# Self-attention of a fused transformer layer in 64-row pairs of heads, with its first half's maxima taken in the last cross-attention unit

**Profiler page.** How to read it: one execution, slowest core, us unless ns; L and a number is a source line. 1 busy time by engine, 2 the same in 40 slices (tenths; PEclk the granted TensorE clock), 3 DMA queues, 4 the chain that set the end, 5 groups by cost and what they waited for, 6 DMA issues and landing times.

```text
span 1550.1 us, 26997 instructions
## 1 busy us (share of the span) xinstructions
PE 1424.1 (92%) x11216; PEld 566.5 (37%) x11216; DVE 1226.4 (79%) x1438; ACT 1059.2 (68%) x1879; POOL 66.1 (4%) x80
## 2 busy tenths in 40 slices
PE   5678889999999999999999999999889688888999
PEld 3344333333333333333333333333222343333333
DVE  5899979999999999999999999996220767853433
ACT  1110578888888888888888888887888244675333
POOL 8000600000000000000000000000000000000000
PEclk7575799999999999999999999999999587999999
DMA  6131430000034000005200001000024170000000
GB/s 221 57 97 34 65 48 1 1 8 1 1 45 49 1 8 1 1 2 65 29 1 8 1 2 23 1 1 1 1 38 55 36 157 10 0 1 1 1 0 14
DMA packets 25112, 42.34 MB, mean 27 GB/s; under 512 B 4382, under 2 KB 16646, under 8 KB 24350
## 3 DMA queue, kind: packets, MB, share of 16 engines
q1 hardware_dynamic: 24526, 39.83, 13.1%
q10 hardware_dynamic: 464, 0.79, 0.2%
HBM read 30.90 MB, written 9.70 MB: 26 GB/s over the span
## 4 chain that ended last, share of the span: by engine, by line
DVE 50%; PE 42%; ACT 4%; issue 3%; DMA 1%; ACTq 0%; SPq 0%; DVEq 0%
DVE PM L932 43%; PE ps L1140 11%; PE ps L1105 8%; PE ps L1094 4%; PE ps L1456 4%; PE ps L1425 3%; DVE C L1039 3%; ACT PR L689 2%; PE ps L1414 2%; PE ps L1381 2%; PE ps L1118 2%; PE ps L1400 2%; ACT flat L748 1%; PE ps L1224 1%; ACT PR L632 1%
## 5 line engine op out<-in xcount | busy, mean ns | idle before, releaser
L932 DVE TENSOR_REDUCE PM<-ps 128x2 f32<-128x1024 f32 (+1 forms) x832 | 971.4, 1184 | 42.4 <-PE ps L1094 37.1
L632 ACT ACTIVATE PR<-ps 128x512 f32<-128x512 f32 (+3 forms) x1592 | 841.8, 583 | 186.2 <-PE ps L1105 104.8
L1094 PE MATMUL ps<-KS,QU 64*128 64x512 f32 (+1 forms) x1664 | 576.2, 471 | 35.4 <-DVE PM L932 23.6
L1105 PE MATMUL ps<-QU,KS 64*128 64x512 f32 x1400 | 514.1, 447 | 0.0
L1140 PE MATMUL ps<-PR,Vf 128*32 128x256 f32 (+1 forms) x6000 | 508.2, 409 | 2.9 <-issue 2.5
L1105 PEld LDWEIGHTS ps<-QU,KS 64*128 64x128 f32 x1400 | 212.1, 186 | 291.0 <-ACT PR L632 272.0
L1094 PEld LDWEIGHTS ps<-KS,QU 64*128 64x128 f32 x1664 | 234.8, 197 | 80.1 <-DVE PM L932 46.2
L1140 PEld LDWEIGHTS ps<-PR,Vf 128*32 128x32 f32 x6000 | 120.5, 108 | 262.9 <-issue 146.3
L1039 DVE TENSOR_REDUCE C<-ps 128x1 f32<-128x128 f32 (+7 forms) x128 | 91.8, 753 | 29.4 <-PE ps L1383 28.1
L689 ACT ACTIVATE PR<-ps 128x1024 f32<-128x1024 f32 x100 | 95.0, 1024 | 13.7 <-PE ps L1118 13.7
L760 ACT ACTIVATE PR<-ps,b1c 128x512 f32<-128x512 f32 x64 | 43.9, 687 | 82.4 <-PE ps L1425 82.4
(11 more groups left out here) (159 smaller groups left out, 632.7 us busy)
## 6 DMA issues: line engine op xcount, KB each, us to landing
KS<-kparts SPq DMA_DIRECT2D x24, 400.2 KB
kparts<-K SPq DMA_DIRECT2D x12, 512.0 KB, 3.2
ctxT<-in_ctxT SPq DMA_DIRECT2D x12, 256.0 KB, 4.7
KS<-kparts SPq DMA_DIRECT2D x96, 32.0 KB
flat<-q2parts SPq DMA_DIRECT2D x18, 128.0 KB
flat<-k2parts SPq DMA_DIRECT2D x18, 128.0 KB
flat<-in_fc1T SPq DMA_DIRECT2D x1, 2048.0 KB
flat<-in_fc2T SPq DMA_DIRECT2D x1, 2048.0 KB
```

The lines of the kernel that those rows point to most:

```text
L632: act.activation(dst, src, ACT.Exp).then_inc(S["exp_done"], 1)
L932: dve.tensor_reduce(PM[:, 2 * t:2 * t + 2, qb, i], ps[:, bank:bank + 2, 0:cwidth(i)], AX.X, ALU.max)\
L1094: return pe.matmul(ps[:, use_bank(n) + r, 0:cwidth(i)], QU[row, u % 3, t, qb * P:(qb + 1) * P], keys[g % 2][row, t, i * CW:i * CW + cwidth ...
L1105: pe.matmul(ps[:, score_bank(n), :], keys[(u // NHALF) % 2][row, t, kt * P:(kt + 1) * P], QU[row, u % 3, t, :], start=True, stop=True, til ...
```

**Old kernel.**

| what | value |
|---|---|
| median of 3 runs | 1556.49 us (1548.94 to 1561.64) |
| the profiled execution's own time, and its span | 1551.91 us, 1550.1 us |
| PE, DVE, ACT, POOL busy | 1424.1, 1226.4, 1059.2, 66.1 us |
| mean granted clock of TensorE | 0.929 |

**Computes.**

```python
x = x + cross_attention(layernorm(x), ctx, ctx)      # softmax over 6404 keys
z = layernorm(x)
nx = layernorm(z, l1w, l1b)
q, k, v = split(nx @ Wqkv + bqkv)                     # 16 heads of 8
s = where(causal, q @ k.T / sqrt(8), lowest)          # 1024 x 1024 for each head
z = z + softmax(s) @ v @ Wo2 + bo2
x = x + z + moe(layernorm(z, l2w, l2b))               # 8 experts of 512, the top 2 by gate
```

**Modification.**

- Queries and keys of self-attention are split into two float32r parts instead of three bf16 parts. A head takes 64 rows (32 of products, 3 of maxima, the rest fixed), and two heads share the 128 rows. The fixed rows are set by GpSimd instead of copied in.
- The first half's maxima (32 tiles, "m0") are taken in the last cross-attention unit, one a key tile, from key tile 20 on. The steps on the way are at key tiles 3, 4, 11 and 12 instead of 5, 8, 20 and 23.
- A tile of maxima holds two heads; in the second half the foreign and the own 512 keys are separate tiles. The causal mask of the maxima is added by four 64-row matmuls for a tile. The causal mask of the scores, before a matmul, is now a select on GpSimd after the exponential.
- Maxima rows are copied for two heads at once. The second half's steps on the way use slots of the order, and its planned staging time is another.
- The layer norms on the way and in front of the experts get their inverse root on DVE, from an integer guess and three refinements, instead of a square root on ACT, a reciprocal and one refinement.

```diff
+                early = EARLY_MAXIMA.get(kt, [])
+                items += [("pair", u, kt, 0)] + early[:1] + [("pair", u, kt, 1)] + early[1:] + held
...
-            if u == UNITS - 1 and kt in SQRT_AT:
-                items.append(("sqrt", SQRT_AT.index(kt)))
...
-WAY_AT = (5, 8, 20, 23)
-SQRT_AT = (11, 17)
+WAY_AT = (3, 4, 11, 12)
+EARLY_FROM = 20
+def early_maxima():
+    tiles = []
+    for g in range(NG):
+        slots = [("m0", g, (qb, t)) for qb in range(QB) for t in range(PAIRS)]
+        tiles += [slots[0:2]] + [[x] for x in slots[2:]]
+        tiles[-1].append(("m0parts", g))
+        if g == 1:
+            tiles.insert(len(tiles) - len(slots) + 2, [("m0rows", 0)])
+    assert EARLY_FROM + len(tiles) <= KT
+    return {EARLY_FROM + k: x for k, x in enumerate(tiles)}
+EARLY_MAXIMA = early_maxima()
+M0 = [x for kt in EARLY_MAXIMA for x in EARLY_MAXIMA[kt] if x[0] != "m0parts"]
+M0_USE = {x: n for n, x in enumerate(M0)}
...
+def slots2(half):
+    return [(qb, t, c) for qb in range(QB) for t in range(PAIRS) for c in range(half + 1)]
+def own_keys_last(slots):
+    return sorted(slots, key=lambda x: x[2])
+def width2(half, qb, c):
+    return ((qb + 1) * P, True) if c == half else (QH, False)
...
-    way = [(0, 1800), (2500, 2000), (6000, 3500), (10500, 3500), (15500, 700), (18000, 1400), (20500, 1300),
-           (23000, 1900)]
-    staging = 16000
+    way = [(1500, 1400), (3300, 2900), (5500, 5400), (10800, 5200), (16900, 700), (18400, 1500), (20000, 2100)]
+    staging = 11500
...
-                    sp.wait_ge(S[t + "_p3"], half + 1)
-                    put(parts[:, :, n].rearrange("j p n -> p j n"), splits[half][k][2], S[t + "stored"])
+                    sp.wait_ge(S[t + "_l"], half + 1)
+                    put(parts[:, :, n].rearrange("j p n -> p j n"), splits[half][k][1].bitcast(F32), S[t + "stored"])
                 for k, (t, parts, dst) in enumerate((("q2", q2parts, q2s), ("k2", k2parts, k2s))):
                     sp.wait_ge(S[t + "stored"], 16 * (half + 1))
-                    src = parts[:, :, n].rearrange("j (h d) n -> j d h n", d=HD)
-                    for j in range(PARTS):
-                        for i in range(PARTS):
-                            r = (PARTS * j + i) * HD
-                            put(dst[half][r:r + HD, :, :], src[j if k else i], S[t + f"_in{half}"])
+                    for j in range(SPLIT):
+                        for i in range(SPLIT):
+                            src = parts[j if k else i, :, n].rearrange("(t r d) n -> r d t n", r=2, d=HD)
+                            for r in range(2):
+                                row = 64 * r + (SPLIT * j + i) * HD
+                                put(dst[half][row:row + HD, :, :].bitcast(F32), src[r], S[t + f"_in{half}"])
...
+            def fixed_rows(dst, value):
+                for r in range(2):
+                    for t in range(0, H // 2, 2):
+                        pool.memset(dst[64 * r + TERMS:64 * r + 64, t:t + 2, :].bitcast(F32), value)\
+                            .then_inc(S["fixed2"], 1)
+            pool.wait_ge(S["av_done"], APU * (UNITS - 2))
+            fixed_rows(Q20, 0.0)
+            fixed_rows(K20, 1.0)
+            for t in ("q2stored", "k2stored"):
+                pool.wait_ge(S[t], 16)
+            fixed_rows(Q21, 0.0)
+            pool.wait_ge(S["av_done"], APU * UNITS)
+            fixed_rows(K21, 1.0)
+            pool.wait_ge(S["fixed2"], 32)
+            for what, u, x in ITEMS2:
+                if what != "score" or x[1] != PAIRS - 1:
+                    continue
+                g, half = unit2(u)
+                kt = x[0]
+                if kt < half * QB:
+                    continue
+                c0, a = cols2(half, kt), ABASE2[u] + kt
+                pool.wait_ge(S["exp_done"], SBASE2[u] + HG * (kt + 1))
+                block = PR[:, a % STEP, :, c0:c0 + P]
+                pool.affine_select(block, block, [[0, HG], [1, P]], ALU.is_ge, 0.0, base=0, channel_multiplier=-1)\
+                    .then_inc(S["causal"], 1)
...
-                if what == "sqrt":
-                    ln_sqrt(3 + u, half_blocks[0])
-                    act.activation(exp_warm[:, :], cols[:, 0:1], ACT.Exp)
...
-                    for h in range(HG - 1):
-                        act.activation(q2s[half][ROWS1:ROWS2, g * HG + h, :],
-                                       ps[32 * h:32 * h + PARTS, 2 * (n % 2), :], ACT.Copy)\
-                           .then_inc(S["shift2_rows"], 1)
+                    act.activation(q2s[half][TERMS:ROWS, PAIRS * g:PAIRS * (g + 1), :],
+                                   ps[TERMS:ROWS, 2 * (n % 2):2 * (n % 2) + 2, :], ACT.Copy).then_inc(S["shift2_rows"], 1)
...
+            def refine(r, t, v):
                 link(dve.tensor_tensor(t, r, r, ALU.mult))
                 link(dve.tensor_tensor(t, t, v, ALU.mult))
                 link(dve.tensor_scalar(t, t, -0.5, 1.5, ALU.mult, ALU.add))
                 link(dve.tensor_tensor(r, r, t, ALU.mult))
+            def layernorm_rows(src, dst, last, blocks=slice(0, NB), root=None):
+                bs = range(blocks.start, blocks.stop)
+                v, r, t = ve[:, blocks], rs[:, blocks], nt[:, blocks]
+                if root is not None:
+                    dve.wait_ge(S["ln_sqrt"], root)
+                    link(dve.reciprocal(r, sd[:, blocks]))
+                else:
+                    link(dve.tensor_scalar(t.bitcast(I32), v.bitcast(I32), 1, None, ALU.logical_shift_right))
+                    link(dve.tensor_scalar(r.bitcast(I32), t.bitcast(I32), -1.0, 1597463007.0, ALU.mult, ALU.add))
+                    refine(r, t, v)
+                    refine(r, t, v)
+                refine(r, t, v)
...
+                if what == "m0":
+                    qb, t = item[2]
+                    n = M0_USE[item]
+                    dve.wait_ge(S["m0_ready"], n + 1)
+                    dve.tensor_reduce(PM[:, 2 * t:2 * t + 2, qb, u:u + 1], ps[:, 0:2, 0:(qb + 1) * P], AX.X, ALU.max)\
+                       .then_inc(S["m0_free"], 1)
...
-                    h, qb = divmod(t, QB)
-                    w = (half * QB + qb + 1) * P
+                    qb, pair, c = t
+                    w, _ = width2(half, qb, c)
                     dve.wait_ge(S["p1_ready"], n + 1)
-                    tile = ps[:, bank:bank + 2, :].rearrange("p a n -> p (a n)")
-                    dve.tensor_reduce(C32[:, h, qb:qb + 1], tile[:, 0:w], AX.X, ALU.max, negate=True)\
+                    dve.tensor_reduce(PM2[:, 2 * pair:2 * pair + 2, qb, c], ps[:, bank:bank + 2, 0:w], AX.X, ALU.max)\
                        .then_inc(S["p1_free"], 1)
-                    if t == TILES - 1:
+                    if t == slots2(half)[-1]:
                         dve.wait_ge(S["p1_free"], n + 1)
-                        negated_maxima_parts(None)
+                        negated_maxima_parts(PM2[:, :, :, :])
...
+            def mask_pair(bank, w):
+                for part in range(2):
+                    for r in (1, 0):
+                        row = slice(64 * r, 64 * r + 64)
+                        eye, mask = (identb, maskq) if part == 0 else (swapped[:, 0, :], swapped[:, 1, :])
+                        i = pe.matmul(ps[:, bank + r, w - P:w], eye[row, :], mask[row, :], start=False, stop=True,
+                                      skip_group_check=True, tile_position=(64 * r, 0))
+                return i
...
+                if what == "m0":
+                    qb, t = item[2]
+                    n = M0_USE[item]
+                    if n == 0:
+                        for k in ("q2_in0", "k2_in0"):
+                            pe.wait_ge(S[k], 16 * 8)
+                        pe.wait_ge(S["fixed2"], 16)
+                        pe.wait_ge(S["swapped_in"], 16 * 4)
+                        pe.wait_ge(*ways[0][5][3:])
+                        pe.wait_ge(*ways[0][6][3:])
+                    else:
+                        pe.wait_ge(S["m0_free"], n)
+                    for r in (1, 0):
+                        row = slice(64 * r, 64 * r + 64)
+                        pe.matmul(ps[:, r, 0:(qb + 1) * P], Q20[row, PAIRS * u + t, qb * P:(qb + 1) * P],
+                                  K20[row, PAIRS * u + t, 0:(qb + 1) * P], start=True, stop=True, tile_position=(64 * r, 0))
+                    mask_pair(0, (qb + 1) * P).then_inc(S["m0_ready"], 1)
...
-                    h, qb = divmod(x, QB)
-                    head = g * HG + h
-                    q0 = (half * QB + qb) * P
+                    qb, t, c = x
+                    w, diagonal = width2(half, qb, c)
                     fill(n)
-                    for a in range(0, q0 + P, 512):
-                        w = min(512, q0 + P - a)
-                        pe.matmul(ps[:, bank + a // 512, 0:w], q2s[half][0:PROD, head, qb * P:(qb + 1) * P],
-                                  k2s[a // QH][0:PROD, head, 0:w], start=True, stop=True)
```

(145 more changed lines are left out.)

191 lines of the change are left out of this document (101 added, 90 removed).

**Forecast.** The prediction took DVE to set self-attention's pace and saw no room on PE or ACT at the last unit's end. Self-attention minus 27 and last unit plus 15 gave minus 12, so 1544 us, range 1510 to 1568.

**Effect.** Change in run time: +1.4%.

| what | before | after |
|---|---|---|
| median of 4 runs | 1554.72 us (1548.94 to 1561.64) | 1574.11 us (1566.17 to 1580.41) |
| ratio, 95% interval | | 1.0144, 1.0102 to 1.0186 |
| profiled execution, its span | 1551.91 us, 1550.1 us | 1580.41 us, 1578.7 us |
| last cross-attention unit, from output copy to output copy | 115.6 us | 139.7 us |
| self-attention, from that copy to the first expert matmul | 210.5 us | 214.7 us |

The account below looks back on a forecast made before the run.

Parts of the forecast that it names:

- the stop at key tile 20: Last cross-attention unit: PE, running in order, stands still 5 to 18 us because staging outlasts the gap behind the projections.
- plus 15 us: Last cross-attention unit: net lengthening from the added maxima, the activation-table loads saved and PE standing still, 15 us.
- minus 27 us: Self-attention: net gain of 27 us, from minus 35 for an earlier second-half start and plus 8 for new costs.
- copies of 20 to 33 us: Staging of queries and keys: a tenth less data in larger pieces, estimated at 20 to 33 us against about 42 before.
- a lead of 17 us: Last cross-attention unit: the maxima start at key tile 20, eight tiles (17 us) behind the projections.
- 14 us, less 5 of slack and 5 of activation-table loads: Last unit: 32 maxima tiles with masking matmuls add 14 us on PE; slack takes 5, four fewer ACT table loads save 5.
- these 35 us: Self-attention: second half's maxima begin about 50 us behind the output copy instead of 85, as queries arrive first: minus 35.
- The adverse case: Whole kernel: staging keeps 42 us, PE idles 25 us at tile 20, second half starts late: about 1575 us.
- The 8 us: Self-attention: unpaired 64-row scores in a wider type on a busy TensorE, and waits for GpSimd's masking, add 8 us.

**Why the prediction was wrong.**

**The main cause of the measured outcome** is that TensorE (PE in the rows), which runs its list of work in order, stood still twice for DMA copies of self-attention's queries and keys from DRAM, for which the kernel before never waited: 24.1 us at key tile 20 of the last cross-attention unit, where the moved maxima begin, and 13.6 and 4.0 us at the second half's first maxima. Each stop was followed by work at half clock. Versions of the changed kernel that load these operands early, from other data that are already stored, take the stops away and leave the rest of the work as it is. With the first half's loaded early the kernel took 1.2% less than the changed kernel (ratio to before 1.0019 instead of 1.0144); with the second half's, 1.2% less (1.0027); with both, 3.0% less (0.9841), which is faster than before.

**The step that failed: what the copies cost TensorE.** The forecast put the stop at key tile 20 at 5 to 18 us and the last unit at plus 15 us. For self-attention it put minus 27 us, and nothing for a second stop. In the profiled executions the last unit grew by 24.1 us and self-attention by 4.2 us. So 9 us of the miss lie in the last unit and 31 us in self-attention.

**In the last unit, both sides of a difference were off.** The forecast set copies of 20 to 33 us against a lead of 17 us between the projections and key tile 20 (by these figures the stop is 3 to 16 us, not 5 to 18). From the issue of the store to DRAM to the landing of the last copy it took 36.5 us: 2.9 us for the store and 33.6 us for the copies, so the upper end of the estimate covers the copies alone. The lead was 12.4 us. The 17 us are right from the start of the projections (1109.02 us), but their split into parts on VectorE (DVE) had to end before the store could be issued, at 1113.87, and TensorE stopped at 1126.3.

The estimate's lower end counted on larger pieces to raise the rate. In this execution they did not: 64 to 68 GB/s, where the smaller pieces before had run at 61 to 93. The 2.1 MB of 16 copies at 65 GB/s are 32 us; the DMA view of the kernel before held this rate already. The rate is not fixed, though: with the moved maxima packed two a key tile from key tile 33 on, the same copies at the same place of the order ran at 86 GB/s and moved data for about 25 us instead of 32. While nothing else was copied, the mean busy share of the 16 DMA engines was 0.50 (20 us of the stop, 62 GB/s): half of the engines' time was unused.

The Trainium skill, "DMA: Bandwidth & Descriptors", section "Why a DMA increments its semaphore by 16 and not by 1", says that a copy is spread over the largest number of engines, up to 16, that divides the outermost dimension of both its sides. Each of these copies has 8 rows outermost, so by that rule it runs on 8 engines. The share of 0.50 agrees; a copy with 16 rows outermost was not tried.

**The moved maxima cost less than forecast.** The forecast gave them 14 us, less 5 of slack and 5 of activation-table loads, so plus 4 us net in the last unit. With the first half loaded early, and so without the stop, that unit took 112.9 us (112.8 with both halves loaded early), against 115.6 before: the net is minus 2.7. A wait of 24 us and half clock behind it turned that into plus 24.1 (139.7 us).

**The self-attention stage gave nothing instead of minus 27 us.** The forecast let the second half's maxima begin once its queries had landed, 50 us behind the last unit's output copy instead of 85, and took 8 of these 35 us off again. The stage went from 210.5 to 214.7 us. The queries did land 53 us behind the output copy, but half of the maxima also need the second half's own keys, which landed 72 us behind it: the forecast counted from the queries alone. TensorE, in order, waited 13.6 us for the queries and 4.0 us for the keys. Store and copies took 42.8 us here; the expert weights, issued right behind, shared the DMA engines. The start that it compared with was also too late: it was read from the chain of waits, which shows wide maxima at 1287 us before, 85 us behind the copy, but a chain holds only what ended last. DVE began the second half's first maxima, the first 640 wide, 77.5 us behind the copy:

```profile
1279.03 1.69 DVE L1039 TENSOR_REDUCE C<-ps 128x1 f32<-128x640 f32 x2
```

With the second half loaded early the stage took 190.8 us (194.6 with both halves loaded early), 16 to 20 us less than before, so the direction of this term was right and its size was about two thirds of the forecast. What holds the rest is open.

**The adverse case came true, in part by luck.** The forecast named, as its way to slower, copies that keep their 42 us, 25 us of idling at key tile 20 and a late second half, at 1575 us. Measured were 24.1 us of idling and 1574 us. But the first half's copies took 36.5 us and not 42; the idling came out as named because the lead was shorter too, 12.4 us instead of 17.

**What did not matter.** The 8 us were charged for the unpaired 64-row scores and for waits on GpSimd's masking. TensorE waited 1.1 us for GpSimd's selects, and the chain goes through GpSimd for some 3 us more at the stage's end. With the causal mask of the scores put back on TensorE, on top of both early loads, the kernel took 1.1% more. What the 64-row scores cost alone, and the inverse roots on DVE, was not tried.

**What to carry to other kernels.**

Before work that consumes a staged copy is moved earlier, take the copy's duration from the trace, from the issue of the store to DRAM to the last landing, and compare it with the time between the store's issue, not the producer's start, and the consumer in the new order; one trace gives one value, and the same copies moved data here for about 25 us in one execution and 32 us in another. A copy that no one waits for may be far longer than its consumer can bear, and an engine that runs in order pays the whole difference, and then some at half clock. Larger pieces shorten a copy only if the pieces were what limited it; a mean DMA share of 0.50 while nothing else was copied, as here, says to look elsewhere first.

**What the runs showed of the hardware.**

TensorE's clock stayed low even where it had work. In the last 39 us of self-attention PE was busy for 32.88 of 38.97 us, and the granted clock was 0.56, at the lower level of 1.2 GHz for most of it. In the kernel before PE was busy for 29.85 of the last 35.60 us, at the full 2.4 GHz throughout (granted clock 1.00):

```profile
1376.34:1411.94 35.60, 29.85 (x238) 9.71 (x234) 2.69 (x10) 28.12 (x63) 0.00 (x0) 1.00 0.00 0
```

The chain there, of the changed kernel and then of the kernel before, shows a key tile of the last unit:

```profile
1409.59 1.86 PE ps L1548 x8
...
1413.72 1.87 PE ps L1548 x8
```

```profile
1397.40 1.00 PE ps L1414 x8
...
1399.86 0.99 PE ps L1414 x8
```

The step from one key tile to the next is 4.13 us against 2.46 us at full clock. The two kernels also differ in their score matmuls, so not all of this is the clock's; the eight value matmuls, of the same form in both, took 1.86 us against 1.00. Ahead of the fall PE had been busy for 0.94 us of the 2 us from 1398 and 1.65 us of the 2 us from 1400, still at full clock; from 1402 to 1404 us it was busy for 1.41 us and the clock fell (mean 0.69). Every changed form, with the stops or without, was at 0.50 for some 20 us near the end of the stage, and so was the one with the mask back on TensorE, in an execution well over its median. What lowered the clock there is open, and so is what it cost.
